# A decoder's closing mixture of experts: shared steps between the expert pairs, seven row slots, moments on ScalarE

## The diff under test

Steps 16 to 23 of the shared feed-forward are cut into twelve pieces of three matmuls each and put between the operations of the pairs, four pairs to a step; their 24 first matmuls are the step's gate and up, the last 12 the down product of the step before. The pairs now have two PSUM banks between them (one for the transposed tokens and the down product, one for gate, up and the transposed hidden rows). Their gate and up product has the tokens as the stationary operand (64 columns) and both weights moving (256 columns), so that the hidden rows come out by token and are transposed once more on TensorE. Steps 24 to 31 follow the pairs. In each of them two tiles get their expert rows instead of one. The gathered rows have seven slots instead of three, the first seven tiles' gathers are issued at once, and the eight stored tiles have a place each. For tiles 0 to 11 ScalarE makes the moments, in two passes (sum, then squares of the differences, by accumulated sums); VectorE and GpSimd close them in pairs. Tiles 12 to 15 keep bn_stats.

```diff
+    ROWS = 7
+    AHEAD = 7
 ...
+        def shared_part(pe, n, i):
+
+            g, f = n // NF, n % NF
+            if i < 8:
+                which, taken, full = ((IN, silu_done, gate_full), (UP, hidden_done, up_full))[i // 4]
+                if i == 0:
+                    pe.wait_ge(w_hi_done, n + 1)
+                    pe.wait_ge(w_lo_done, n + 1)
+                if i % 4 == 0:
+                    pe.wait_ge(taken, n)
+                for m in range(i % 4 * 3, i % 4 * 3 + 3):
+                    j, dk = m // DK, m % DK
+                    w, a = ((w_hi, hi(g)), (w_lo, hi(g)), (w_hi, lo(g)))[j]
+                    mm = nc.tensor.matmul((gate_ps, up_ps)[i // 4][:, 0, :], w[:, n % WRING, which, dk * P:(dk + 1) * P],
+                                          a[:, :, dk, :], start=(m == 0), stop=(m == 3 * DK - 1))
+                if i % 4 == 3:
+                    mm.then_inc(full, 1)
+            elif n > FIRST:
+                down_tile(pe, n - 1, i - 8)
 ...
                 def e_transpose(n):
                     i = n % SLOT
                     pe.wait_ge(ex_ld[i], ring(n, SLOT))
-                    if n >= 2:
-                        pe.wait_ge(ex_t_done, n - 1)
-                    if n == 1:
-                        pe.wait_ge(y_done, EARLY)
+                    if n >= 1:
+                        pe.wait_ge(ey_done, n - 1)
                     for dk in range(DK):
-                        mm = nc.tensor.transpose(e_t_bank(n)[:, dk * P:(dk + 1) * P], e_x[i][:, dk * P:(dk + 1) * P],
+                        mm = nc.tensor.transpose(e_bank[:, dk * P:(dk + 1) * P], e_x[i][:, dk * P:(dk + 1) * P],
                                                  ident[:, :])
                     mm.then_inc(et_full, 1)
 
@@ -4144,27 +4183,28 @@
                     i = n % SLOT
                     pe.wait_ge(ew_ld[i], 5 * ring(n, SLOT))
                     pe.wait_ge(ex_t_done, n + 1)
-                    for bank, w, taken, full in ((gate_ps, e_gate_w[i], es_done, eg_full),
-                                                 (up_ps, e_up_w[i], eh_done, eu_full)):
-                        if n >= 2:
-                            pe.wait_ge(taken, n - 1)
-                        elif n == 0:
-                            pe.wait_ge(hidden_done, FIRST)
+                    if n == 0:
+                        pe.wait_ge(hidden_done, FIRST)
+                    else:
+                        pe.wait_ge(eh_t_done, n)
+                    for dk in range(DK):
                         for e in range(2):
                             tokens = slice(e * CAP, (e + 1) * CAP)
-                            for dk in range(DK):
-                                mm = nc.tensor.matmul(bank[:, n % 2, tokens], w[:, e, dk, :],
-                                                      e_x_t[n % 2][:, dk, tokens], start=(dk == 0),
-                                                      stop=(dk == DK - 1))
-                        mm.then_inc(full, 1)
+                            mm = nc.tensor.matmul(e_mid[tokens, 0:2 * P].rearrange("p (s f) -> p s f", s=2),
+                                                  e_x_t[n % 2][:, dk, tokens], e_gate_up_w[i][:, :, e, dk, :],
+                                                  start=(dk == 0), stop=(dk == DK - 1), skip_group_check=True)
+                    mm.then_inc(eg_full, 1)
+
+                def h_transpose(n):
+                    pe.wait_ge(eh_done, n + 1)
+                    nc.tensor.transpose(e_mid[:, 2 * P:3 * P], e_hidden[n % 2], ident[:, :]).then_inc(eh_full, 1)
 
 ...
-                for n in range(PAIRS):
-                    e_gate_up(n)
-                    if n + 1 < PAIRS:
-                        e_transpose(n + 1)
-                    e_down(n)
-                pe.wait_ge(es_done, PAIRS)
-                pe.wait_ge(eh_done, PAIRS)
-
-                gate_up(pe, FIRST)
-                pe.wait_ge(ex_t_done, PAIRS)
+                for n in range(FIRST, FIRST + NF):
+                    for q in range(PAIRS // NF):
+                        m = PAIRS // NF * (n - FIRST) + q
+                        e_gate_up(m)
+                        shared_part(pe, n, 3 * q)
+                        if m + 1 < PAIRS:
+                            e_transpose(m + 1)
+                        shared_part(pe, n, 3 * q + 1)
+                        h_transpose(m)
+                        shared_part(pe, n, 3 * q + 2)
+                        e_down(m)
+
+                gate_up(pe, FIRST + NF)
+                down(FIRST + NF - 1)
 ...
+                def moments(n):
+
+                    act.wait_ge(rows_done, (n + 2) * TOPK)
+                    for i in (n, n + 1):
+                        if i >= 1:
+                            act.wait_ge(sum_done, i)
+                            act.wait_ge(square_done, n)
+                        nc.scalar.activation(thrown, summed(i), ACT.Copy, accum_out=sums[:, i:i + 1]
+                                             ).then_inc(sum_done, 1)
+                    act.wait_ge(sum_done, n + 2)
+                    nc.scalar.activation(mean_neg[:, n:n + 2], sums[:, n:n + 2], ACT.Copy, scale=-1.0 / D
+                                         ).then_inc(mean_done, 1)
+                    act.wait_ge(mean_done, n // 2 + 1)
+                    for i in (n, n + 1):
+                        if i > n:
+                            act.wait_ge(square_done, i)
+                        nc.scalar.activation(thrown, summed(i), ACT.Square, bias=mean_neg[:, i:i + 1],
+                                             accum_out=squares[:, i:i + 1]).then_inc(square_done, 1)
 ...
+                    if mixed(n):
+                        if n == FIRST:
+                            e_take_x(0)
+                        for q in range(PAIRS // NF):
+                            m = PAIRS // NF * (n - FIRST) + q
+                            e_silu(m)
+                            if m + 1 < PAIRS:
+                                e_take_x(m + 1)
+                            e_take_hidden(m)
                             if m > 0:
                                 e_store(m - 1)
-                        e_store(PAIRS - 1)
+                            if q == 0 and n > FIRST:
+                                weights_hi(act, n + 1)
+                                load_weights(act, n + 3)
+                            if q == 1:
+                                silu(n)
+                            if q == 2:
+                                hidden_high(n)
+                        if n == FIRST + NF - 1:
+                            e_store(PAIRS - 1)
+                            weights_hi(act, n + 2)
+                            load_weights(act, n + 4)
+                        continue
                     if n == 0:
 ...
+                dve.wait_ge(weights_ready, 1)
+                for n in range(FIRST, FIRST + NF):
+                    for q in range(PAIRS // NF):
+                        m = PAIRS // NF * (n - FIRST) + q
+                        e_hide(m)
+                        if q == 0 and n > FIRST:
+                            weights_lo(dve, n + 1)
+                        if q == 2:
+                            hide_product(n)
+                        if q == 3:
+                            hide_low(n)
+                        e_take_y(m)
+                weights_lo(dve, FIRST + NF + 1)
+                for t in range(TOK):
+                    take_output(EARLY + t)
+
+                def add_tile(j):
+                    if j < EARLY:
+                        dve.wait_ge(base_ld[j], 16)
+                        add_rows(j, summed(j))
+                    elif j < EARLY + TOK:
+                        add_rows(j, summed(j))
+                    else:
+                        dve.wait_ge(x_ld[j % TOK], 16 * GROUPS)
+                        add_rows(j, x[:, j % TOK, :])
+
+                for n in range(FIRST + NF, STEPS):
+                    j = 2 * (n - FIRST - NF)
+                    hide_product(n)
+                    add_tile(j)
+                    hide_low(n)
                     if n + 2 < STEPS:
                         weights_lo(dve, n + 2)
-                    j = n - FIRST - 1
-                    if 0 <= j < EARLY:
-                        dve.wait_ge(base_ld[j % SLOT], ring(j, SLOT))
-                        add_rows(j, base[j % SLOT])
-                        statistics(j, base[j % SLOT])
-                    elif EARLY <= j < EARLY + TOK:
-                        add_rows(j, y[:, j % TOK, :])
-                        statistics(j, y[:, j % TOK, :])
-                    elif j >= EARLY + TOK:
-                        dve.wait_ge(x_ld[j % TOK], 16 * GROUPS)
-                        add_rows(j, x[:, j % TOK, :])
-                    if n == STEPS - 1:
-                        add_rows(B - 1, x[:, TOK - 1, :])
-                    if n % NF == NF - 1:
-                        for t in range(TOK):
-                            take_output(n // NF * TOK + t)
```

(117 more changed lines are left out.)

100 lines of the change are left out of this document (62 added, 38 removed).

## What the kernel has to compute

```python
def _L1_ffn_ref(x, router_w, router_bias, gate_w, up_w, down_w, sh_gate_w, sh_up_w, sh_down_w):
    E, K, F = (64, 4, 128)          # experts, chosen for each token, width of one
    S, SF, CAP = (2, 128 * 4, 64)   # shared parts, their width, tokens kept for an expert
    flat = x.reshape(b * t, d)      # 2048 tokens of 512
    logits = flat @ router_w.T
    scores = jax.nn.softmax(logits, axis=-1)
    _, topk_idx = jax.lax.top_k(logits + router_bias, K)
    ...
    xg = flat[tok_table]
    g = jnp.einsum('ecd,efd->ecf', xg, gate_w)
    u = jnp.einsum('ecd,efd->ecf', xg, up_w)
    y = jnp.einsum('ecf,edf->ecd', jax.nn.silu(g) * u, down_w)
    out = jnp.zeros_like(flat).at[tok_table.reshape(-1)].add((y * w_table[..., None]).reshape(-1, d))
    sg = jnp.einsum('nd,sfd->nsf', flat, sh_gate_w)
    su = jnp.einsum('nd,sfd->nsf', flat, sh_up_w)
    out = out + jnp.einsum('nsf,sdf->nd', jax.nn.silu(sg) * su, sh_down_w)
    return out.reshape(b, t, d)
...
x = _layernorm(x + _L1_ffn_ref(...), axis=-1)
```

## Where the time went without the edit

| what | value |
| --- | --- |
| median of three runs | 3165.44 us |
| the profiled execution | 3160.55 us |
| its span | 3158.4 us |
| PE, DVE, ACT, POOL busy | 92%, 66%, 52%, 29% |
| first down product of the pairs to the last (the chain of waits) | 2832.8 to 2998.6 us |
| steps 16 to 31 and the closing of the tiles | 2998.6 to 3158.4 us |
| end of the last row addition | 3139.9 us |
| one row addition on VectorE | 0.75 us |
| VectorE's low part of a step's weights | 1.76 us |
| GpSimd's power and shift of a tile | 0.57 and 0.19 us |

### One profiled run, no edit

How to read it: one execution, slowest core, us unless ns; L and a number is a source line. 1 busy time by engine, 2 the same in 40 slices (tenths; PEclk the granted TensorE clock), 3 DMA queues, 4 the chain that set the end, 5 groups by cost and what they waited for, 6 DMA issues and landing times. The chain is left out here.

```text
span 3158.4 us, 57436 instructions
## 1 busy us (share of the span) xinstructions
PE 2900.5 (92%) x21643; PEld 1712.2 (54%) x21644; DVE 2091.5 (66%) x2694; ACT 1634.8 (52%) x2788; POOL 930.8 (29%) x1389
## 2 busy tenths in 40 slices
PE   7999879999899799999999997999999997989997
PEld 4444323333567578888887773222222226767775
DVE  5777878998644544444553458999999963741177
ACT  4555537777455533333333331899999983321132
POOL 3555433333200010212112455233333320001164
PEclk9999979999999999999999998999999997999998
DMA  4233526555410244544541224233333333359985
GB/s 124 80 101 103 159 76 160 155 160 152 136 33 20 71 149 124 162 136 142 173 130 51 84 81 145 78 96 96 96 96 96 98 91 111 127 174 392 353 255 172
DMA packets 370693, 413.61 MB, mean 131 GB/s; under 512 B 61729, under 2 KB 247073, under 8 KB 369186
## 3 DMA queue, kind: packets, MB, share of 16 engines
q1 hardware_dynamic: 221552, 258.35, 26.3%
q10 hardware_dynamic: 126338, 94.40, 9.7%
q0 software_dynamic: 22528, 57.19, 5.8%
HBM read 299.82 MB, written 108.92 MB: 129 GB/s over the span
## 5 line engine op out<-in xcount | busy, mean ns | idle before, releaser
L557 ACT ACTIVATE c_probs<-c_st 128x512 f32<-128x512 f32 x1536 | 834.7, 597 | 174.0 <-PE c_st L473 162.6
L247 DVE TENSOR_REDUCE c_maxes<-c_s 128x2 f32<-128x1024 f32 x753 | 882.1, 1211 | 43.7 <-PE c_s L237 42.2
L490 PE MATMUL c_o<-c_probs,c_v_aug 128*32 128x256 f32 x6144 | 498.8, 397 | 46.4 <-ACT c_o_raw L567 28.5
L237 PE MATMUL c_s<-c_k_st,c_q_st 48*128 48x512 bf16 (+1 forms) x1506 | 331.6, 438 | 43.6 <-DVE c_maxes L247 24.5
L473 PE MATMUL c_st<-c_q_st,c_k_st 51*128 51x512 bf16 (+1 forms) x1536 | 321.9, 395 | 7.9 <-DVE c_y L604 5.1
L490 PEld LDWEIGHTS c_o<-c_probs,c_v_aug 128*32 128x32 f32 x6144 | 124.6, 108 | 318.6 <-issue 214.4
L237 PEld LDWEIGHTS c_s<-c_k_st,c_q_st 48*128 48x128 bf16 (+1 forms) x1506 | 96.4, 125 | 368.5 <-issue 252.9
L3345 DVE TENSOR_TENSOR f_w_lo<-f_w_raw,f_w_hi 128x1536 fp32r<-128x1536 f32 x64 | 116.8, 1826 | 96.2 <-ACT f_w_hi L3321 96.1
L473 PEld LDWEIGHTS c_st<-c_q_st,c_k_st 51*128 51x128 bf16 (+1 forms) x1536 | 143.6, 128 | 58.7 <-issue 23.9
L3321 ACT ACTIVATE f_w_hi<-f_w_raw 128x1536 fp32r<-128x1536 f32 x64 | 95.2, 1488 | 85.4 <-PE f_out_ps L3311 43.8
L3670 POOL CAST f_parts<-f_ctx 128x512 bf16<-128x512 f32 x16 | 13.8, 862 | 399.4 <-DMA f_ctx<-in_ctx 399.4
(11 more groups left out here) (491 smaller groups left out, 5891.5 us busy)
## 6 DMA issues: line engine op xcount, KB each, us to landing
f_w_raw<-in_f_win ACTq DMA_DIRECT2D x88, 256.0 KB, 3.1
f_w_raw<-in_f_wup ACTq DMA_DIRECT2D x88, 256.0 KB, 3.4
f_w_raw<-in_f_wdown ACTq DMA_DIRECT2D x88, 256.0 KB, 3.7
c_o_dram<-c_o_raw SPq DMA_DIRECT2D x64, 256.0 KB, 2.7
f_x<-x_dram SPq DMA_DIRECT2D x48, 256.0 KB, 3.8
c_k_dram<-f_parts ACTq DMA_DIRECT2D x96, 128.0 KB, 2.7
c_q_dram<-a_parts SPq DMA_DIRECT2D x96, 128.0 KB, 2.4
c_q_st<-c_q_dram SPq DMA_DIRECT2D x128, 96.0 KB, 2.2
```

Source lines behind the costliest of these rows:

```text
L237: mm = nc.tensor.matmul(out[:, half, :], q_st[r:r + ROWS, s, i, tt * P:(tt + 1) * P], k_st[r:r + ROWS, s, i, :], start=True, stop=True)
L247: nc.vector.tensor_reduce(maxes[:, j % 2, :].rearrange("p (h r) -> p h r", h=2)[:, :, i * KT + tt], s1_ps[:, i, :, :] if pair is None else ...
L490: mm = nc.tensor.matmul(o_ps[32 * h:32 * h + 32, queries], v_aug[:, (j // NG) % NBS, st, head_of(j, h), :], probs[:, (st * 4 + i * 2 + hal ...
L557: nc.scalar.activation(probs[:, e % 8, :], st_ps[:, st_bank(j, e), :], ACT.Exp).then_inc(exp_done, 1)
```

## Measured

The kernel needs nearly the same time, 0.35% less.

The changed kernel takes 3154.32 us (median of 20 runs, 3142.39 to 3175.47), the kernel before took 3166.15 us in the 20 runs beside it (3147.47 to 3194.04). The ratio is 0.9965 with a 95% interval from 0.9948 to 0.9982: 0.35% faster, 11 us, and clear of the noise. The profiled execution took 3153.10 us, its span is 3151.3 us.

What follows compares the result with a forecast made beforehand. GpSimd's 64 gathers, startable only after the last pair's store, were to set the end: from near 3026 to near 3122 us, then some 26 us of tail, span near 3147. Predicted 3153 us, range 3136 to 3172.

Steps and rivals of the forecast that it cites:

- The pairs' stretch was near the limit of TensorE and of the DMA engines at once: Among the pairs: TensorE busy 49.67 of 50 us, DMA at 395 GB/s, so eight steps placed there alone hide little.
- Gate and up of a pair fall from 3.76 to 2.15 us: In each pair: with one more transpose, about 3.8 us; with a quarter shared step 5.95 us, 190 us for 32.
- GpSimd's gathers then set the end: Behind the last pair's store: 64 gathers, 91 to 95 us, and 5 for the powers, from near 3026 to near 3122.
- The forecast's terms: GpSimd's gathers: one costs 1.19 us and 0.3 between two, near 1.45 to 1.5 under VectorE's load; 5 us for the powers.
- VectorE has 9.6 us of work in a step under GpSimd's 12.5: Steps behind the pairs: two tiles' additions, VectorE's products and the weights' low part take 9.6 us, under GpSimd's 12.5.
- Landing, last additions, bn_stats of four tiles and the store follow as before: Tail behind the last gather: claimed unchanged, some 26 us, with the span ending near 3147 us.
- The strongest way to a slower kernel: Pairs: single banks stall TensorE, 7 us a pair, 224 us the block; time near 3187 us; slower overall given 0.11.

## Afterwards

### Why the time was as predicted, and where steps missed

The forecast was 3153 us; measured were 3154.32, and the limit that was to set the end, GpSimd's gathers, is the one the traces show. The main cause of the measured outcome: the change takes 47 us of work from TensorE and gains 11, because behind the pairs GpSimd's 64 gathers of expert rows set the end. They can't start before the last pair's rows are stored, and with eight shared steps among the pairs they start 18.5 us later than before. With eight shared steps behind the pairs instead of sixteen, and two tiles closed in each instead of one, the stretch from the first gather to the end fell from 154.0 to 126.4 us; 98.5 us of it are the gathers, which run without a wait for data (3024.9 to 3123.4 us). So 27.6 us were won and 18.5 given back in the two traces. With half of these gathers left out, and every addition kept, the kernel took 3139.2 us, and from a common instruction at the start of the pairs to the end 320.7 us instead of 340.5.

Hitting the total so closely was in part luck. In the pairs two errors cancelled each other, as told below. The span was forecast 4.3 us too short, and the median lay 3.0 us above the profiled span, where 6 us had been allowed. The 20 runs spread from 3142.39 to 3175.47 us.

Point by point:

- *The pairs' stretch was near the limit of TensorE and of the DMA engines at once, so that placing eight shared steps into it hides little unless the pairs' own products get cheaper.* The limits are as said: with the cheaper products and the shared steps behind the pairs, a pair still took 5.15 us (5.28 before), at 397 GB/s, while TensorE was busy 37.67 of 50 us. That kernel took 3191.4 us, 37 more than the changed one; a part of that is its closing, which begins only at step 24. Shared steps between pairs with the old products were not run, so that they would hide little is argued from TensorE's 49.67 busy us of 50 before the change, and not shown.
- *Gate and up of a pair fall from 3.76 to 2.15 us, one transpose is added, and a pair with a quarter of a shared step takes 5.95 us by TensorE's work, with the bytes (5.8 us) just inside.* The length was right: a mean of 5.94 us from down product to down product, 5.84 from store to store, and 190 us from the first pair's gate and up (2830.4 us) to the end of the last pair's down product (3020.3 us). Its parts were not, and that they add up to it is luck. The products take 1.73 us, and an undisturbed pair takes 5.6 us, not 5.95; the rest is mainly a stop of 1.3 to 2.1 us in every fourth pair, which the forecast did not have, where ScalarE waits for VectorE's low part of the weights before it issues the next loads. With these loads issued one pair later TensorE's waits for VectorE's product fell from 8.3 to 0.3 us and its waits for weights grew from 3.6 to 10.7 us; the stretch from the first store to the last went only from 181.1 to 177.5 us, at 398 GB/s in its best 50 us. An estimate from these numbers: 2.29 MB at 398 GB/s take 5.75 us, so the bytes lie closer under the measured time than the 5.6 us of TensorE's work, and the forecast had the order of the two limits the other way round, at a distance of 0.2 us.
- *GpSimd's gathers then set the end: from about 3026 us, 91 to 95 us and 5 for the powers, to about 3122 us.* Right: 3024.9 to 3123.4 us, 98.5 us, of which the 64 gathers' own time is 73.4. The forecast's terms give 96 to 100 us and an end at 3122 to 3126, of which it took the lower edge; and the part ahead of the pairs was 2.0 us longer in this trace than in the one before, so a difference of 1 or 2 us says nothing here. That it is the instructions and not their bytes was assumed; with rows of half the length the time from the first gather to the last was 97.4 us instead of 97.6.
- *VectorE has 9.6 us of work in a step under GpSimd's 12.5.* The order is right, the distance too large: its steps took 10.5 to 14 us, for it waits up to 3.6 us for ScalarE's squares and silu. With half of the gathers left out 20 us came through, not the some 43 that GpSimd lost.
- *Landing, last additions, bn_stats of four tiles and the store follow as before, some 26 us.* 27.9 us were measured from the end of the last gather, and not as before: there VectorE's additions set the end, and the last gather's landing, 4.4 us, was hidden behind them. Now VectorE waits for the last landing, 7.35 us, and from the end of the last gather to the end of the additions it is 9.6 us instead of 7.5; what follows took 18.3 us (18.5 before).
- *The strongest way to a slower kernel: the two banks of the pairs make TensorE wait in each, 7 us a pair.* It did not come: in 160 us of the stretch TensorE waited 3.4 us for VectorE's copy out of the shared bank, 2.5 of them once, when that copy waited for a store to land, and 5.7 us for the product that ScalarE's stop had delayed.

The forecast span of 3147 us was 4.3 us too short, of which the tail is 1.9 and the end of the gathers 1.4; the rest is rounding in the sum, as 3122 and 26 are 3148.

What each part of the change is worth, by the experiments: the largest part is the shared steps between the pairs (with them behind the pairs 37 us more, in a kernel whose closing waits for step 24). Seven row slots matter, since with five the kernel took 3165.0 us, at a ratio of 0.9992 to the kernel before: GpSimd then waited 11.0 us for closing values that depend on earlier tiles' additions. ScalarE's two passes for the moments are worth some 2 us or nothing: with bn_stats put back on VectorE the kernel took 3154.4 us.

### What to carry to other kernels

Ask of a stage that is said to be bound by one engine which second limit lies right under the first; here TensorE and the DMA engines were both full among the pairs, and cheaper products with nothing in the room they made shortened the stretch by 4 us only. When work is moved forward into a stage, whatever may only start at the stage's end is moved back with it, 18.5 us here: count its chain from there to the end before counting the engine that was relieved. For a row of gathers on GpSimd count instructions, not bytes; here 1 KB and 2 KB for each token took the same time.

### What the runs showed of the hardware

- A gather's time depends on what VectorE does beside it. The timeline of GpSimd in the changed kernel (start, duration, what, and the idle time before it):

```profile
3034.93 0.95 POOL L4696 DMA_INDIRECT f_early<-f_rows_dram,f_read_slot  x1 [0.30 <-issue]
3036.18 1.12 POOL L4696 DMA_INDIRECT f_early<-f_rows_dram,f_read_slot  x1 [0.30 <-issue]
3037.61 1.28 POOL L4696 DMA_INDIRECT f_early<-f_rows_dram,f_read_slot  x1 [0.30 <-issue]
3039.19 2.08 POOL L4696 DMA_INDIRECT f_early<-f_rows_dram,f_read_slot  x1 [0.30 <-issue]
```

  and of VectorE at the same time:

```profile
3034.94 3.11 DVE L4559 SCALAR_TENSOR_TENSOR f_base<-f_early,f_sel_w,f_base 128x512 f32<-128x512 f32 x4 [4.75 <-DMA f_early<-f_rows_dram,f_read_slot]
3038.09 0.69 DVE L4542 TENSOR_TENSOR f_hidden_lo<-f_hidden,f_hidden_hi 128x512 fp32r<-128x512 f32 x1
3038.70 1.75 DVE L3931 TENSOR_TENSOR f_w_lo<-f_w_raw,f_w_hi 128x1536 fp32r<-128x1536 f32 x1
```

  Over all 64 gathers of the changed kernel: a gather took 0.95 us while VectorE was idle (1.00 in two cases right behind the powers), and also 0.95 while VectorE worked only on an operand that comes out of PSUM, where TensorE puts its products; 0.95 to 1.45 us beside the additions; and 1.21 to 2.09 where it overlapped the low part of the weights, the three of 2.08 to 2.09 the low part and then an addition. In sum the gathers took 73.4 us, where 64 at 0.95 would be 60.8. The Trainium skill, page "GPSIMD Engine Reference", section 1, Specifications, has GpSimd's SBUF interfaces shared with VectorE, with contention from instructions that have two SBUF inputs; the additions and the low part of the weights have them, and the trace agrees, with a price that differs between the two.
- The most that the DMA engines moved in a window of 50 us among the pairs was 398 GB/s, at a share of 1.06 (with the weight loads one pair later); among pairs without shared steps between them it was 397. The Trainium skill, page "Perfetto Trace Analysis", section Roofline, names about 435 GB/s in sum for the 16 engines; no window of 50 us that was read here came nearer than 398.
- Behind the pairs, where TensorE waits for VectorE (26.1 us in six waits), the granted clock was 0.83 to 0.94 in five windows of 20 us from 3020 to 3120 us (1.00 there in the kernel before), a mixture of stretches at 2.4 GHz and at 1.2 GHz. Behind a wait of 3.68 us one matmul of a down product follows the other after 0.43 us, behind one of 2.17 us after 0.23. GpSimd waited for no data while this went on, so it did not set the end.
